# Unread TensorE products ahead of the experts, the row-pair sums and the first maxima

### Which function is being tuned?

```python
x = x + 0.5 * ffn(_layernorm(x), ...)    # causal attention, then 8 experts, each token to its 2 best
x = x + attn(_layernorm(x), ...)         # 16 heads of 8, causal softmax over 256 tokens
x = x + 0.5 * ffn(_layernorm(x), ...)

# in ffn, after its own attention:
probs = softmax(x @ router_weight); top_p, top_i = top_k(probs, 2)
act = gelu(einsum('ech,ehf->ecf', tokens_of_expert, moe_w1))
exp_out = einsum('ecf,efh->ech', act, moe_w2)
moe[token] += exp_out * gate
```

### What was edited?

`hold_clock` issues products of the identity with itself, 512 columns in bfloat16, into a PSUM bank whose content nobody reads. They are placed: during each half's last six scatters (GpSimd counts a semaphore behind each of them, and five products follow each count), six behind the last scatter's landing; in front of the sums of row pairs (8 behind the last expert product, 12 when the answers have landed, 6 behind each of the first two loads); and one behind each head of the first maxima, 16 in `Projections` and 8 in the attention block. TensorE also waits for the seventh copy of V before the first head.

```diff
+            paced, PACED = sm("paced"), 6
+
...
                                 Z2[:, j, :], None, bounds_check=E * CAP - 1, oob_is_err=False)\
                                 .then_inc(scattered, 16)
+                            if j >= NT - PACED // 2:
+                                pool.sem_inc(paced, 1)
...
+                for r in range(PACED):
+                    pe.wait_ge(paced, r + 1)
+                    hold_clock(pe, py[1], 5)
+                pe.wait_ge(scattered, 16 * 2 * NT)
+                hold_clock(pe, py[1], 6)
                 turn(0, 0)
                 up(0, 0)
                 turn(0, 1)
...
-                        projections.tensor(pe)
+                        projections.tensor(pe, wait_for_answers)
...
+        def hold_clock(pe, bank, count):
+            for _ in range(count):
+                pe.matmul(bank[:, 0:4 * P].rearrange("p (n f) -> p n f", f=P), identb[:, :],
+                          bcast(identb[:, :], 1, 4), start=True, stop=True)
...
+                    hold_clock(pe, pz[0], 8)
+                    wait_for_answers(pe)
+                    hold_clock(pe, pz[0], 12)
+                    for g in range(2):
+                        pe.wait_ge(got[g], 32)
+                        hold_clock(pe, pz[0], 6)
                     for g in range(2, G):
                         pe.wait_ge(got[g], 32)
...
+                    pe.wait_ge(v_copied, G - 1)
                     for h in range(HEADS):
                         scores(pe, At(0, 0), h)
+                        hold_clock(pe, pv[0], 1)
...
                     for h in range(HEADS // 2):
                         scores(pe, At(0, 1), h)
+                        hold_clock(pe, pv_bank, 1)
```

More of the change, by code:

```diff
@@ L1354, in gpsimd, with tensor @@
                         low_parts(n)
-                def tensor(self, pe):
+                def tensor(self, pe, wait_for_answers):
                     def turn(n):
```

### What does the profiler show before the change?

How to read it: one execution, slowest core, us unless ns; L and a number is a source line. 1 busy time by engine, 2 the same in 40 slices (tenths; PEclk the granted TensorE clock), 3 DMA queues, 4 the chain that set the end, 5 groups by cost and what they waited for, 6 DMA issues and landing times. The chain is left out here.

```text
span 1088.3 us, 22050 instructions
## 1 busy us (share of the span) xinstructions
PE 850.0 (78%) x6765; PEld 657.3 (60%) x6765; DVE 794.4 (73%) x2452; ACT 428.3 (39%) x802; POOL 455.4 (42%) x514
## 2 busy tenths in 40 slices
PE   5777756359999958799999999787775626999990
PEld 3444435249999925466666666444543525999990
DVE  6599999525555689788888887569999952555564
ACT  4544332212222356755555556464433221222320
POOL 2011767735554513334333334101176862555451
PEclk9888778669999978799999999898877866999996
DMA  9699011023322243622221110000000102332226
GB/s 197 100 256 251 29 33 57 20 54 95 95 77 65 74 155 101 191 61 61 60 60 60 51 54 18 2 0 1 1 31 33 47 17 60 91 96 64 71 68 231
DMA packets 116882, 83.95 MB, mean 77 GB/s; under 512 B 18286, under 2 KB 106070, under 8 KB 115280
## 3 DMA queue, kind: packets, MB, share of 16 engines
q1 hardware_dynamic: 104736, 66.35, 24.3%
q0 software_dynamic: 9216, 12.40, 3.6%
q10 hardware_dynamic: 2864, 4.40, 1.1%
HBM read 42.74 MB, written 46.73 MB: 82 GB/s over the span
## 5 line engine op out<-in xcount | busy, mean ns | idle before, releaser
L1041 POOL DMA_INDIRECT answers<-prodQ,answer_at x160 | 155.4, 971 | 169.4 <-DVE prodQ L1014 122.4
L783 POOL DMA_INDIRECT queue<-Z,put_at x128 | 167.8, 1311 | 73.1 <-issue 46.2
L973 ACT ACTIVATE prodQ<-pair 128x1024 f32<-128x1024 f32 x80 | 81.9, 1024 | 257.7 <-PE pair L935 257.7
L935 PE MATMUL pair<-prodQ 128*128 128x256 f32 x640 | 158.9, 393 | 2.8 <-ACT prodQ L973 1.6
L1214 DVE TENSOR_REDUCE kT<-bank 128x3 f32<-128x384 f32 x256 | 134.8, 552 | 29.4 <-PE bank L1206 21.9
L945 PE MATMUL bank<-prodQ 128*128 128x128 f32 x1280 | 156.1, 275 | 0.0
L945 PEld LDWEIGHTS bank<-prodQ 128*128 128x128 f32 x1280 | 149.8, 192 | 0.1
L982 DVE TENSOR_SCALAR prodQ<-bank,lnp 128x256 f32<-128x256 f32 x80 | 43.5, 544 | 134.6 <-PE bank L924 134.6
L1565 POOL TENSOR_SCALAR_AFFINE_SELECT prodV<-prodV 128x512 f32<-128x512 f32 x128 | 81.6, 638 | 140.5 <-ACT prodV L1690 140.3
L935 PEld LDWEIGHTS pair<-prodQ 128*128 128x128 f32 x640 | 119.8, 198 | 18.3 <-ACT prodQ L973 2.3
L1690 ACT ACTIVATE prodV<-pair 128x768 f32<-128x768 f32 x128 | 103.5, 811 | 55.6 <-PE pair L1592 55.1
(11 more groups left out here) (230 smaller groups left out, 1709.1 us busy)
## 6 DMA issues: line engine op xcount, KB each, us to landing
queue<-blank SPq DMA_DIRECT2D x2, 5280.0 KB, 36.1
prodQ<-queue SPq DMA_DIRECT2D x80, 132.0 KB, 2.5
answers<-blank SPq DMA_DIRECT2D x2, 4096.0 KB, 29.3
prodQ<-in_L_ffn_moe_w_dram SPq DMA_DIRECT2D x32, 256.0 KB, 3.2
prodQ<-q_parts SPq DMA_DIRECT2D x33, 128.0 KB
V<-answers SPq DMA_DIRECT2D x16, 256.0 KB, 6.8
prodQ<-k_parts SPq DMA_DIRECT2D x22, 128.0 KB
answers<-prodQ,answer_at POOLq DMA_INDIRECT x160, 2.2
```

What stands on the lines that cost most here:

```text
L783: pool.indirect_dma_start(queue, bass.IndirectOffsetOnAxis(ap=put_at[:, j, k:k + 1], axis=0), Z2[:, j, :], None, bounds_check=E * CAP - 1, ...
L935: ins = pe.matmul(st_ps[b][:, :, :].rearrange("p a c -> p (a c)")[:, f * CH:(f + 1) * CH], w1s[u][:, f * P:(f + 1) * P], xeT[b], start=Tru ...
L973: act.activation(hidden[q % 2].rearrange("p a b -> p (a b)"), st_ps[q % 2][:, :, :].rearrange("p a c -> p (a c)"), ACT.Gelu).then_inc(h_re ...
L1041: pool.indirect_dma_start(answers, bass.IndirectOffsetOnAxis(ap=answer_at[q % NCH][:, a:a + 1], axis=0), ye[q % 2][:, a * D:(a + 1) * D], ...
```

### What were the times without the change?

| measure | value |
|---|---|
| time, median of 3 runs (lowest, highest) | 1089.13 us (1087.61, 1090.7) |
| the profiled execution: its time / its span | 1090.08 / 1088.3 us |
| granted TensorE clock, mean over the span | 0.876 |
| PE busy | 850.0 us (78%) |
| DVE (VectorE) busy | 794.4 us (73%) |
| POOL (GpSimd) busy | 455.4 us (42%) |
| ACT (ScalarE) busy | 428.3 us (39%) |

### Did it help?

The edit saved 0.69% of the run time.

The change takes 1082.22 us (median of 4 runs, 1081.44 to 1083.31) against 1089.91 us before (median of 4 runs): the ratio is 0.9931, with a 95% interval of 0.9911 to 0.995. The profiled execution has a span of 1080.4 us and a mean granted clock of 0.903, against 1088.3 us and 0.876.

What follows compares the result with a forecast made beforehand. Three bounds: TensorE at a low clock at the experts' starts, VectorE in the sums and in the first maxima. 1089.1 - 8.6 (starts) - 0.5 (maxima) = 1080 us, 8 times in 10 between 1076 and 1086.5.

Steps and rivals of the forecast that it cites:

- The main cause: Start of the experts: TensorE at a low granted clock makes the first two groups of up products 3.80 and 3.78 us.
- If the clock comes up and survives the wait for the first load, each half saves 4.7 us.: Experts' starts: 2.07 + 2.05 us from two groups of up products, some 0.6 us from turns and first down products.
- its strongest way to a slower kernel: Clock falls before the first load lands, experts gain nothing, unread products in the maxima add 6.6 us: 1096 us.
- Six more instructions between the scatters cost 0.4 us.: GpSimd's scatters before the experts: about 0.4 us taken off the saving of each half for six more instructions.
- In front of the sums I expect nothing.: Sums of row pairs: no gain, as VectorE takes them without idle time and sums ready sooner wait for it.
- In the maxima I count 0.5 us.: First maxima: 18 heads could save 0.15 us each, 2.6 us; counted as 0.5 us, as low clock may stretch heads.
- The forecast of 8.6 us for the starts: Starts of the experts in two halves: 4.7 us each, less about 0.4 us for GpSimd's instructions, together 8.6 us.

### Why the prediction held, and where a step of it failed

The forecast was 1080 us, between 1076 and 1086.5; 1082.22 us were measured, 7.7 us less than the 1089.91 us before. The main cause was named rightly: the experts began at the low clock, and unread products around the last scatters give them the high one sooner. With those products alone the kernel took 1082.21 us, the whole gain. With those at the sums alone it took 1089.26 us and with those at the maxima alone 1089.43, neither to be told from the kernel before. With no products near them, the starts of the experts (from the first load of the queue to the steady pace) took 12.20 to 15.03 us in eight starts of four traces, 13.96 on average; with them 10.52 to 12.42 us in eight starts of four others, 11.09 on average. An estimate from these averages is 5.7 us for the two starts of a kernel; no stretch is known for the other 2 us of the gain.

**"If the clock comes up and survives the wait for the first load, each half saves 4.7 us."** Here the step failed: the clock came up, but it survived the wait in neither half, as the products did not last until the load. They are released by counts that GpSimd issues behind its last six scatters, and the forecast placed these counts between the scatters. The trace shows the last count at 888.7 us and the scatter in front of it ending at 897.27. In the second half the thirty products ran as one piece to 893.79 us, TensorE idled 4.74 us, the clock fell as the next work began (0.56 in 898.5 to 902.4 us), and the first group of up products took 3.60 us: this start saved 2.48 us. In the first half TensorE idled 3.52 us and the clock fell too (0.50 in 224 to 225 us), but it was back at 1.00 in 227 to 228 us, when the first group began: 14.90 us became 10.64, 4.26 us less. So the size was nearly met there, but by a clock that rose a second time in time and not by one that was held. The two other traces with these instructions show the same first half (10.66 and 10.71 us). The forecast had named a fall of the clock before the load as its strongest way to a slower kernel, in which the experts gain nothing; it came, and the starts still saved 6.74 us.

The kernel with the products at the scatters alone and the one without those behind the second sequence's heads have the same instructions at the second start; their gaps were 4.90 and 4.80 us and their first groups took 1.99 and 3.56 us: behind such a gap it is chance. When the products were released by landings instead, 36 ran in one piece past the last landing, the clock stayed at 1.00, and both starts were short, 10.58 and 10.52 us. Even these save 4.3 and 4.4 us and not 4.7: the first two groups take 1.99 us each at the high clock, and the forecast had counted them at the 1.73 us of the later ones. No run keeps the thirty products without the six behind the last landing, or the six without the thirty, so what each is worth stays open.

On the run-ahead, the Trainium skill, GPSIMD Engine Reference, section 2.1, says that an instruction's completion holds back what waits on its semaphore and not the next instruction on GpSimd. The trace agrees, with the 8.6 us between the count and the end of the scatter. On the gap, the Trainium skill, TensorE: Matmul & The Clock Gate, section "Why this matters for your kernels", tells one to avoid idle gaps between bursts of products, since the clock goes back to its lower level. The trace agrees, with 0.50 in 224 to 225 us behind a gap of 3.52 us, and 0.56 in 898.5 to 902.4 us behind one of 4.74.

**"Six more instructions between the scatters cost 0.4 us."** They cost nothing: the last eight scatters start 1.28 us apart before and after, as the counts are given far ahead of them. By luck this made good that 4.7 us was too much for a start.

**"In front of the sums I expect nothing."** Right. TensorE had the sums earlier, but VectorE took its first sum 9.94 us after its first add before and 9.95 after. The stretch behind, up to the last copy of V, was 1.06 us shorter in this trace; with the products at the sums alone no gain was measured, so this is not credited to them.

**"In the maxima I count 0.5 us."** The sign was wrong in this trace. The 16 heads of the first sequence fell to 0.55 us each as hoped, but the attention block began only 0.50 us earlier behind the last copy of V, since ScalarE, with its table load, then waited for the DMA queue that sends the last parts. In two other kernels with these products, those without the second sequence's products and with the release by landings, three of the heads fell into the low clock, 0.96 us apart, and the same stretch took 11.72 us, against 11.59 before. Nor were the unread products needed for the gain: with those at the scatters alone the 16 heads also took 0.55 us each and that stretch also 11.09 us. For the 8 heads of the second sequence the clock was low, before and after: the stretch from the table load to the first exponentials grew by 1.01 us. From the first of these heads to the first exponentials it took 5.25 us before and 5.26 with the products at the scatters alone, and 6.46 with a product behind each head. In one kernel with these products where the clock was high there (the products in front of the experts released by landings), it took only 4.34. A product between heads thus costs time where it meets the low clock; that it ever brought the clock up there is not shown.

**The sum.** The forecast of 8.6 us for the starts was 1.9 us too large (4.26 + 2.48 = 6.74 us in this trace), mostly in the second half. The parts of the trace that the change does not touch came out 1.18 us shorter up to the first load and 0.41 us longer in attention and the second routing: differences between single executions, which a forecast of a few microseconds has to live with.

### What carries over to other kernels?

Find the stretches where TensorE sets the pace and the same group takes twice its later time: only there can a higher clock be worth the busy time that unread products cost. Release such products by the event that ends the wait (a landing, or the one some transfers before it) and make them reach up to the real work, not by a count on the engine that issues the transfers. Here that kept the clock up in the trace; a gain in time over the looser release was not shown. Where another engine takes the results at its own pace, as VectorE did with the sums, leave them out.

### What did the runs show of the hardware?

- A count that GpSimd issues behind an indirect transfer is not held back by it: twelve counts took 17 ns each, and the last came 8.6 us before the end of the scatter in front of it.
- The granted clock can stay up through a gap and fall when the work comes: in 894 to 898.4 us TensorE was idle at 1.00, in 898.5 to 902.4 us it worked at 0.56.
- The same kernel meets the clock differently from one execution to the next. Without unread products near it, a start of the experts took 12.20 to 15.03 us, and two kernels with the same instructions up to the first start, the one before and the one with products at the sums alone, took 14.90 and 12.20 us there. The Trainium skill, TensorE: Matmul & The Clock Gate, section "What's actually happening", says that the activity monitor's window runs freely and is not reset when a kernel starts, so that the point at which the clock rises varies. The runs agree, with first groups of 1.99, 3.56 and 3.60 us behind the same instructions.
